# One sum product for both rows in two of four steps, and the norm's short operands in PSUM

## The edit

In steps 1 and 2 of each image the sum product goes once into the odd banks. VectorE writes sum + difference into the even rows of the output block and sum - difference into the odd rows (the two base additions); then TensorE computes the upper plane alone in the even banks and the lower plane alone in the odd banks, and VectorE adds each to its half of the block. Steps 0 and 3 stay as they were. The two base additions stand between two blocks of statistics in step 1, and between the norm's means and its variance in step 2; the channel statistics move behind the odd addition of step 1, and the shift of the norm ahead of the even addition of step 2. The 1x1 tiles stand elsewhere between the products. In the norm, one operand or the result of each short operation now lies in PSUM, and the off-mean is computed twice, once into each memory. ScalarE's order and GpSimd's stay.

```diff
@@ -116,6 +113,11 @@
         mean_ps = sq_banks[1][:, QC:QC + 2 * KC].rearrange("p (k t) -> p k t", t=2)
         spread_ps = sq_banks[1][:, QC + 2 * KC:QC + 3 * KC]
         shift_ps = sq_banks[1][:, QC + 3 * KC:QC + 3 * KC + 1]
+
+
+        norm_ps = sq_banks[1][:, QC + 3 * KC + 4:QC + 9 * KC + 4].rearrange("p (n k) -> p n k", k=KC)
+        off_mean_ps, variance, r0_part, r0_miss, r0_fix = (norm_ps[:, n, :] for n in range(5))
+        rstd = sq_banks[1][:, QC + 9 * KC + 4:QC + 10 * KC + 4].rearrange("p (k o) -> p k o", o=1)
 
         def pixels(banks):
 
...
@@ -324,31 +329,74 @@
                 else:
                     plane(odd_banks, s // MC, LOWER, s % MC, False, True).then_inc(odd_done, 1)
 
+            def sum_plane(i, s):
+                wait(pe, odd_added, i * SUBS + s)
+                plane(odd_banks, s // MC, SUM, s % MC, True, True).then_inc(sum_done, 1)
+
+            def upper_plane(i, s, part=slice(0, 9)):
+                if part.start == 0:
+                    pe.wait_ge(p_low_done, i * SUBS + s // MC * 2 + 2)
+                    wait(pe, even_added, i * SUBS + s)
+                last = plane(even_banks, s // MC, UPPER, s % MC, True, True, part)
+                if part.stop == 9:
+                    last.then_inc(even_done, 1)
+
+            def lower_plane(i, s, part=slice(0, 9)):
+                if part.start == 0:
+                    pe.wait_ge(base_done, 2 * (i * len(FOUR) + FOUR.index(s) + 1))
+                last = plane(odd_banks, s // MC, LOWER, s % MC, True, True, part)
+                if part.stop == 9:
+                    last.then_inc(odd_done, 1)
+
+            def five(i, s):
+                tiles = list(E1_OF_SUB[s])
+                diff_plane(i, s)
+                upper_rows(i, s, 0)
+                upper_rows(i, s, 1)
+                if tiles:
+                    tile1(i, s, tiles.pop(0))
+                lower_rows(i, s, 0)
+                if tiles:
+                    tile1(i, s, tiles.pop(0))
+                lower_rows(i, s, 1)
+
+            def four(i, s):
+                tiles = E1_OF_SUB[s]
+                diff_plane(i, s)
+                sum_plane(i, s)
+                tile1(i, s, tiles[0])
+                upper_plane(i, s)
+                tile1(i, s, tiles[1])
+                lower_plane(i, s)
+
+            def four_and_norm(i, s, has_next):
+
+                tiles = E1_OF_SUB[s]
+                diff_plane(i, s)
+                if has_next:
+                    group_means(i + 1)
+                sum_plane(i, s)
+                tile1(i, s, tiles[0])
+                upper_plane(i, s, slice(0, 6))
+                if has_next:
+                    group_spread(i + 1)
+                tile1(i, s, tiles[1])
+                upper_plane(i, s, slice(6, 9))
+                lower_plane(i, s, slice(0, 3))
+                tile1(i, s, tiles[2])
+                lower_plane(i, s, slice(3, 9))
+                tile1(i, s, tiles[3])
+
             def period(m, k, has_next, has_second):
                 i, b = m * PER_LOOP + k, k % 2
-                for s in range(SUBS):
-                    tiles = list(E1_OF_SUB[s])
-                    if has_next and s == 2:
-                        group_means(i + 1)
-                    if has_next and s == SUBS - 1:
-                        bias_shift(i + 1)
-                        for n in range(QUARTERS):
-                            squeeze(i + 1, 1 - b, n)
-                    diff_plane(i, s)
-                    upper_rows(i, s, 0)
-                    if has_next and s == 2:
-                        group_spread(i + 1)
-                    if len(tiles) > 2:
-                        tile1(i, s, tiles.pop(0))
-                    upper_rows(i, s, 1)
-                    if tiles:
-                        tile1(i, s, tiles.pop(0))
-                    lower_rows(i, s, 0)
-                    if tiles:
-                        tile1(i, s, tiles.pop(0))
-                    lower_rows(i, s, 1)
-                    if tiles:
-                        tile1(i, s, tiles.pop(0))
+                five(i, 0)
+                four(i, 1)
+                four_and_norm(i, 2, has_next)
+                if has_next:
+                    bias_shift(i + 1)
+                    for n in range(QUARTERS):
+                        squeeze(i + 1, 1 - b, n)
+                five(i, 3)
 
             pe.wait_ge(consts_landed, 5 * 16)
             group_means(0)
...
@@ -600,36 +648,37 @@
                 dve.wait_ge(mean_done, i + 1)
                 dve.wait_ge(channels_done, i * KC + KC)
                 step(i, 1, dve.tensor_tensor(off_mean[:, :], mean_var[:, :, 0], mean_ps[:, :, 0], ALU.subtract))
-                step(i, 2, dve.tensor_scalar(inner_var[:, :], mean_ps[:, :, 1], EPS, None, ALU.add), True)
-                step(i, 3, dve.tensor_tensor(off_square[:, :], off_mean[:, :], off_mean[:, :], ALU.mult))
+                step(i, 2, dve.tensor_tensor(off_mean_ps, mean_var[:, :, 0], mean_ps[:, :, 0], ALU.subtract))
+                step(i, 3, dve.tensor_scalar(inner_var[:, :], mean_ps[:, :, 1], EPS, None, ALU.add), True)
+                step(i, 4, dve.tensor_tensor(off_square[:, :], off_mean[:, :], off_mean_ps, ALU.mult))
 
             def norm_variance(i):
                 dve.wait_ge(spread_done, i + 1)
-                dve.wait_ge(norm_step, i * NORM_STEPS + 3)
-                step(i, 4, dve.tensor_tensor(variance[:, :], inner_var[:, :], spread_ps, ALU.add), True)
+                dve.wait_ge(norm_step, i * NORM_STEPS + 4)
+                step(i, 5, dve.tensor_tensor(variance, inner_var[:, :], spread_ps, ALU.add), True)
 
             def norm_weights(i):
                 dve.wait_ge(std_done, i + 1)
-                step(i, 5, dve.reciprocal(r0[:, :], std[:, :]), True)
-                step(i, 6, dve.tensor_tensor(r0_square[:, :], r0[:, :], r0[:, :], ALU.mult), True)
-                step(i, 7, dve.tensor_tensor(r0_miss[:, :], r0_square[:, :], variance[:, :], ALU.mult), True)
-                step(i, 8, dve.tensor_scalar(r0_fix[:, :], r0_miss[:, :], -0.5, 1.5, ALU.mult, ALU.add), True)
-                step(i, 9, dve.tensor_tensor(rstd[:, :], r0[:, :], r0_fix[:, :], ALU.mult), True)
+                step(i, 6, dve.reciprocal(r0[:, :], std[:, :]), True)
+                step(i, 7, dve.tensor_tensor(r0_part, r0[:, :], variance, ALU.mult), True)
+                step(i, 8, dve.tensor_tensor(r0_miss, r0[:, :], r0_part, ALU.mult), True)
+                step(i, 9, dve.tensor_scalar(r0_fix, r0_miss, -0.5, 1.5, ALU.mult, ALU.add), True)
+                step(i, 10, dve.tensor_tensor(rstd[:, :, 0], r0[:, :], r0_fix, ALU.mult), True)
                 wait(dve, squeeze_done, i * QUARTERS)
-                step(i, 10, dve.tensor_tensor(wsq[:, :, :], wsq_raw[:, :, :],
-                                              rstd[:, :].unsqueeze(2).broadcast_to([P, KC, S]), ALU.mult), True)
+                step(i, 11, dve.tensor_tensor(wsq[:, :, :], wsq_raw[:, :, :], rstd.broadcast_to([P, KC, S]),
+                                              ALU.mult), True)
 
             def norm_shift(i):
                 wait(dve, shift_done, i)
-                step(i, 11, dve.tensor_tensor(shift_parts[:, :, :], wsq[:, :, :],
+                step(i, 12, dve.tensor_tensor(shift_parts[:, :, :], wsq[:, :, :],
                                               mean_ps[:, :, 0:1].broadcast_to([P, KC, S]), ALU.mult), True)
-                step(i, 12, dve.tensor_reduce(shift_terms[:, :], shift_parts[:, :, :].rearrange("p k o -> p o k"),
+                step(i, 13, dve.tensor_reduce(shift_terms[:, :], shift_parts[:, :, :].rearrange("p k o -> p o k"),
                                               AXIS.X, ALU.add))
 
             def norm_bias(i):
                 dve.wait_ge(shift_done, i + 1)
                 wait(dve, rows_done, i * QUARTERS)
-                step(i, 13, dve.tensor_tensor(sq_bias[:, :], sq_bias_raw[:, :], shift_ps, ALU.subtract))
+                step(i, 14, dve.tensor_tensor(sq_bias[:, :], sq_bias_raw[:, :], shift_ps, ALU.subtract))
 
             def combine(i, g, group):
                 done = i * SUBS + g * 2 + group
@@ -654,20 +703,42 @@
                                   planes[:, 2 * group:2 * group + 2, :, :].rearrange("p n r c -> p (n r) c"),
                                   plane_rows(p_high[g], group).bitcast(F32), ALU.subtract).then_inc(p_low_done, 1)
 
+            def stage_free(m, k, s):
+
+                use = k * SUBS + s
+                wait(dve, stage_stored[use % STAGES], (m * (PER_LOOP * SUBS // STAGES) + use // STAGES) * 16)
+
+            def base(m, k, s):
+
+                i, block = m * PER_LOOP + k, stage[(k * SUBS + s) % STAGES][:, :, :]
+                dve.wait_ge(diff_kept, i * SUBS + s + 1)
+                stage_free(m, k, s)
+                dve.wait_ge(sum_done, i * len(FOUR) + FOUR.index(s) + 1)
+                dve.tensor_tensor(of_parity(block, 0), pixels(odd_banks), diff[:, :, :, :],
```

(58 more changed lines are left out.)

## The computation

```python
x = x + conv(_gn(x))          # x: (32, 512, 56, 56), _gn with 32 groups

def conv(x):                  # weights and biases left out of the arguments
    s  = relu(einsum('oc,nchw->nohw', squeeze_w, x) + squeeze_b)        # 512 -> 64
    e1 = relu(einsum('oc,nchw->nohw', expand1x1_w, s) + expand1x1_b)    # 64 -> 256
    e3 = relu(conv_general_dilated(s, expand3x3_w, strides=(1, 1), padding=1) + expand3x3_b)
    return concatenate([e1, e3], axis=1)
```

## Baseline

| | before |
|---|---|
| time, median of 3 runs | 1669.99 us (1660.36 to 1672.65) |
| the profiled execution's own time | 1665.11 us |
| span of the profiled execution | 1662.3 us |
| TensorE matmul busy | 1584.6 us (95%) |
| VectorE busy | 1191.1 us (72%) |
| ScalarE busy | 816.2 us (49%) |
| GpSimd busy | 1142.4 us (69%) |
| mean ReLU of half a block (L418, ScalarE) | 950 ns |
| mean addition of the even rows (L663, VectorE) | 973 ns |
| TensorE's waits between 700 and 1000 us (six images), total | 3.2 us |
| between 700 and 1000 us, mean off_square (L604) and rstd (L617), 128x4 | 1183 and 1303 ns |
| there, mean variance (L609) and r_miss (L615), 128x4 | 158 and 162 ns |
| there, mean shift_parts (L624) and shift_terms (L626) | 410 and 627 ns |

### Its profile

The page is one execution under the profiler, slowest core; times in us unless marked ns, Lnnn a source line. Parts: engine busy times, 40 slices in busy tenths (PEclk is TensorE's granted clock), DMA queues, the critical chain, the costliest instruction groups (busy, mean ns, idle before and its releaser), DMA issues.

```text
span 1662.3 us, 39292 instructions
## 1 busy us (share of the span) xinstructions
PE 1584.6 (95%) x15360; PEld 1350.4 (81%) x15360; DVE 1191.1 (72%) x2144; ACT 816.2 (49%) x1057; POOL 1142.4 (69%) x603
## 2 busy tenths in 40 slices
PE   3599999999999999999999999999999999999997
PEld 1588889888889887889888789877888887888877
DVE  4877677777677787676777677777777777777842
ACT  1354555554555554555555455544555554555544
POOL 4766776666776666776666776656776666766667
PEclk9799999999999999999999999999999999999999
DMA  8377867767867667867667767667776677767634
GB/s 288 114 256 272 294 232 254 256 247 272 306 239 258 243 242 267 286 241 258 252 247 272 279 242 260 250 251 274 261 261 242 247 269 275 259 228 254 246 122 175
DMA packets 140615, 415.12 MB, mean 250 GB/s; under 512 B 8592, under 2 KB 8976, under 8 KB 140432
## 3 DMA queue, kind: packets, MB, share of 16 engines
q1 hardware_dynamic: 70800, 207.05, 37.0%
q10 hardware_dynamic: 69632, 205.54, 32.3%
HBM read 207.03 MB, written 205.52 MB: 248 GB/s over the span
## 4 chain that ended last, share of the span: by engine, by line
POOL 36%; issue 36%; PE 22%; DVE 3%; DMA 1%; POOLq 1%; ACT 1%; SPq 0%; ACTq 0%; DVEq 0%
POOL stage L515 21%; POOL image L507 11%; PE squeeze L255 6%; PE odd L286 6%; PE even L286 5%; POOL s_low L500 4%; PE shared L286 3%; PE shared L302 2%; DVE pieces L583 1%; DMA image<-x_dram 1%; DVE off_square L604 1%; POOLq L514 0%; DVE p_low L653 0%; SPq L201 0%; DVE planes L646 0%
## 5 line engine op out<-in xcount | busy, mean ns | idle before, releaser
L515 POOL TENSOR_TENSOR stage<-stage,image 128x784 f32<-128x784 f32 x256 | 499.5, 1951 | 246.5 <-ACT stage L418 246.5
L507 POOL TENSOR_TENSOR image<-e_kept,image 128x784 f32<-128x784 f32 x256 | 505.3, 1974 | 139.1 <-ACT e_kept L410 138.6
L583 DVE BATCH_NORM_STATS2 pieces<-image 128x6 f32<-128x392 f32 x1024 | 491.9, 554 | 9.8 <-DMA image<-x_dram 9.2
L418 ACT ACTIVATE stage<-stage,e_bias 128x784 f32<-128x784 f32 x256 | 243.3, 950 | 255.1 <-DVE stage L669 153.8
L410 ACT ACTIVATE e_kept<-shared,e_bias 128x784 f32<-128x784 f32 x256 | 234.3, 915 | 239.5 <-PE shared L302 234.0
L255 PE MATMUL squeeze<-image,wsq 128*64 128x392 f32 x2048 | 345.9, 496 | 0.0
L255 PEld LDWEIGHTS squeeze<-image,wsq 128*64 128x64 f32 x2048 | 145.6, 138 | 179.4 <-issue 179.4
L286 PE MATMUL even<-p_high,w_low 64*128 64x398 f32 x1536 | 267.8, 344 | 0.0
L286 PE MATMUL even<-p_low,w_high 64*128 64x398 f32 x1536 | 266.9, 343 | 0.0
L286 PE MATMUL even<-p_high,w_high 64*128 64x398 f32 x1536 | 265.8, 341 | 0.1
L286 PE MATMUL odd<-p_low,w_high 64*128 64x398 f32 x1536 | 265.8, 341 | 0.0
(11 more groups left out here) (63 smaller groups left out, 2069.7 us busy)
## 6 DMA issues: line engine op xcount, KB each, us to landing
image<-x_dram SPq DMA_DIRECT2D x256, 784.0 KB, 7.1
out_dram<-image ACTq DMA_DIRECT2D x128, 784.0 KB, 4.3
out_dram<-stage ACTq DMA_DIRECT2D x128, 784.0 KB, 5.8
image<-expand_w_dram SPq DMA_DIRECT2D x2, 576.0 KB, 11.4
wsq_raw<-squeeze_w_dram SPq DMA_DIRECT2D x1, 128.0 KB, 13.2
image<-expand_w_dram SPq DMA_DIRECT2D x2, 64.0 KB, 12.3
averager<-group_mean_dram SPq DMA_DIRECT2D x1, 64.0 KB, 10.1
sq_bias_raw<-squeeze_b_dram SPq DMA_DIRECT2D x2, 0.2 KB, 9.6
```

The costliest lines, as they stand in the source:

```text
L418: act.activation(rows_of, rows_of, ACT.Relu, bias=e_bias[:, chunk:chunk + 1]).then_inc(e3_relu, 1)
L507: pool.tensor_tensor(res, e1_kept[j % 2][:, :, :], res, ALU.add).then_inc(e1_out, 1)
L515: pool.tensor_tensor(rows_of, rows_of, x_rows, ALU.add).then_inc(e3_out, 1)
L583: dve.bn_stats(pieces[:, k, 2 * q + h, :], images[b][:, k, h, q * QC:(q + 1) * QC]).then_inc(pieces_done, 1)
```

## On the chip

New time over old: 1.0268, so slower.

The changed kernel took 1711.28 us (median; 1710.53 to 1714.89), against 1666.75 us for the kernel before in the same comparison: a ratio of 1.0268, with a 95% interval of 1.0231 to 1.0306. It is slower by 2.7%, 4.7 us under the 1716 us predicted and inside the range.

A forecast was written before the change was run, and what follows sets the result against it. TensorE, busy in 95% of the span, was taken as the bound. Waits of 5.3 us an image against 3.26 saved, old waits of 0.5 mostly gone: net about 1.5 us in 31 images, some 46 us slower; 1716 us, 1685 to 1745.

The forecast's parts named there:

- three new waits: TensorE's waits in steps 1 and 2, since ScalarE's order is unchanged: 5.3 us an image against 3.26 saved.
- the saving: One nine-pair product dropped in each of steps 1 and 2: 3.26 us an image, 104 us in 32 images.
- the old waits that go: TensorE's waits in the kernel before, 0.5 us an image, expected mostly to go.
- The first wait: Step 2's difference product waits for step 1's last 1x1 unload, behind ReLU and VectorE's even addition: about 2.4 us.
- The second wait: A 1x1 tile right behind the spread product waits for the previous unload, which ScalarE does behind the root: 1.6 us.
- the third: Step 2's last tile waits for an unload behind ReLU and the even addition, which follows the whole norm: 1.3 us.
- The short operands in PSUM: In the norm, they spare the long off_square and rstd; TensorE's old waits, 0.5 us an image, mostly go.
- The rival: From the follow-up moving all three unloads: four base additions, 3.9 us more VectorE work an image, set the pace; no chance given.
- The way to a gain: Statistics and norm end early, waits shrink to a third, most dropped products count: about 1625 us; chance of faster 0.10.

## Review

### Why the prediction was right

The forecast was 1716 us, a loss by three new waits of TensorE that outweigh two dropped products an image; 1711.28 us was measured. **The main cause is ScalarE's order: unloads of the shared PSUM banks stand in its queue behind work that VectorE now releases late.** With those unloads moved ahead, and nothing else altered, the kernel takes 1594.23 us instead of 1711.28, 4.1% under the kernel before. The mechanism was forecast. That the sum came within 5 us is in part luck: the saving was put 32 us too high (104 us, 71.7 measured in TensorE's busy time), and the idle time that the waits add, less the old waits that go, 30 us too high (5.3 less 0.5 us in 31 images, 149 us, against 119.3).

- *The first wait, step 2's difference product for step 1's last unload, was put at 2.4 us.* One image's trace shows 2.14 us, and the longest in the run is 2.5. The step that carried it held: VectorE's two base additions (sum plus and sum minus difference), statistics and addition of the even rows, then ScalarE's ReLU and unload follow one another. Moving that unload alone gave 1648.68 us, 63 us less.
- *The second wait, for an unload behind the root, was put at 1.6 us, and the third, of the last 1x1 tile for the unload behind the norm, at 1.3.* They measured 1.43 and 0.72 in that image; the third was mis-sized, mostly on TensorE's side. The last tile began 6.26 us after the spread product, TensorE's small matmul for the norm (868.10 less 861.84), where the forecast had 6.4, but TensorE was there only after 5.5 us, not 5.1. Together the three waits come to 4.4 us an image (some 135 us in 31), against 5.3 forecast.
- *The two waits of step 2 lie one after the other in front of the same end.* The forecast counted the second in when it placed the third, and the run with the root moved behind the unload bears that out: the second wait went, the third grew from 0.72 to 1.75 us, and TensorE's idle time changed by 5 us. Nor do the three places add in time: moved ahead one by one, the unloads change it by -63, +69 and -7 us (the last not clear of the noise), together by -117.
- *The saving was put at 104 us.* TensorE's busy time fell by 71.7. With the three unloads ahead it fell by 92.2 (1584.6 to 1492.4), of which the short operands alone bring 13.3 (1584.6 to 1571.3). So the dropped products are worth 78.9 us (1571.3 against 1492.4, both at a mean granted clock of 0.992): the term was 25 us too high, and no run here shows why. Of the 92.2 the changed kernel lacks 20.5, which goes with a mean granted clock of 0.984 against 0.992; the forecast had no term for the clock.
- *The short operands in PSUM were taken as the end of waits of 0.5 us an image, some 15 us.* By themselves, in the kernel before, they bring 2.0% (1633.21 us), about twice that: TensorE's idle time falls by 18.1 us and its busy time by 13.3, at a mean granted clock of 0.992 against 0.989. With these operands in SBUF the four-product steps take 1841.86 us, 10.5% over the kernel before: the change is a loss of 10.5% from one half, of which the other half takes back 131 us. The forecast did not see how much the second half is worth once the norm stands ahead of the even addition that TensorE's last tile depends on.
- *The rival, that VectorE's four added base additions set the pace, falls.* They are all there in the kernel of 1594.23 us, and VectorE's share is 77% in it. The way to a gain that the forecast named, waits that shrink to a third, did not come about: 4.4 us an image of the 5.3 were there.

Open: why the granted clock falls after waits of about 2 us in some runs and hardly in others. The changed kernel has waits of 2.14, 1.43 and 0.72 us in an image and a mean of 0.984; with the last unload of step 2 moved, and the third wait gone, the mean is 0.973. Within the changed kernel, waits of 2.12 and 2.11 us at the same place of two images ended in stretches of 4 us that were granted 1.00 (1217 to 1221 us) and 0.57 (1268 to 1272 us), so the length of a wait and its place in the image do not settle it alone.

### What to carry to other kernels

When work is taken off the busiest engine, follow each of its next instructions back to the buffer that it reuses, and from there through the program order of the engine that frees it: a ready unload behind an operation that waits for a third engine is a wait of the busiest one. Price a wait by what stands behind it, too: one taken away in front of a fixed end comes back in the next. Before two halves of a change are judged together, time each alone; here one gives 2.0% and the other costs 10.5%.

### What the runs showed of the hardware that was not expected

- TensorE's granted clock can cost more than the waits that go before its fall. With ScalarE's root of the norm moved behind an unload, idle time grew by 5 us and busy time by 66.3 us for the same matmuls; a stretch of 4 us behind a wait of 1.75 us was granted 0.57. The Trainium skill (TensorE: Matmul & The Clock Gate, "What's actually happening") has the clock at one of two levels, 1.2 or 2.4 GHz, by how busy the engine was; the stretches between 0.57 and 1.00 agree.
- A short VectorE operation can take as long as GpSimd's addition beside it. With the norm's operands in SBUF, two operations on 128x4 elements took 1.76 and 1.79 us in one image, against 169 and 167 ns with an operand or the result in PSUM, and a multiplication of 128x256 elements took 1740 ns on average over six images, against 420 ns.
